# A convolution in fast tap products: the first layer of the first group skewed over eight input buffers, and the next group's first layer spread over more leaves

## The edit

- The first eight batches get an input buffer each (two that were there, six in the room of the differences, which is not yet used then); their transposed form has two buffers and their float16 parts four (the leaf operands' own ring). All eight are loaded without a wait. Each engine's program for these batches is written as a loop over steps in which the stages of different batches stand side by side: in step i VectorE normalises batch i and splits batch i - 2, TensorE turns batch i - 1 and convolves batch i - 3, ScalarE writes y of batch i - 4. The turning of the tap weights is dealt out anew over these steps.
- The second group's batches are done at leaves 6 to 22, one in every two leaves, in place of 14 to 22, one in every leaf. Its last four batches come first (`batch_of`): they go into the half of the second y room that is free after the table `pair` is last read (leaf 8), the other four into the half that is free after leaf 17.
- For that the y room has the batch as its outermost index. The operands of the differences and their parts are then eight rows of 132 (or 131) words in place of one run of 1056 (or 1055).

The diff, cut to its core (functions that were only moved into the loop are left out):

```diff
-        ys = [carve(r, 0, (PHASES, KD, G, EW))[0] for r in yroom]
-        yflat = [carve(r, 0, (PHASES, CW))[0] for r in yroom]
+        ys = [carve(r, 0, (G, PHASES, KD, EW))[0] for r in yroom]
+        yrows = [carve(r, 0, (G, PHASES, KW))[0] for r in yroom]
         cos = [carve(r, 0, (KD, G, N))[0] for r in yroom]
...
+def batch_of(j):
+
+    return j + 4 - 8 * (j >= 12) if 8 <= j < 16 else j
...
+        after_raw = 4 * KD * 2 * N + 2 * CW
+        first_x = xa + [carve(work_room, after_raw + i * NB * D, (NB, D))[0] for i in range(G - 2)]
+        first_h32 = [h32, carve(work_room, KD * D * TAPS, (KD, N))[0]]
+        first_hh, first_hl = ([t[:, i, :, :].rearrange("p g w -> p (g w)")[:, 0:KD * N].rearrange("p (k n) -> p k n", k=KD)
+                               for i in range(XRING)] for t in (chs, cls))
+        assert KD * D * TAPS + KD * N <= after_raw
+        x_of = lambda j: first_x[j] if j < G else xa[j % 2]
+        h32_of = lambda j: first_h32[j % 2] if j < G else h32
+        hh_of = lambda j: first_hh[j % XRING] if j < G else hh
+        hl_of = lambda j: first_hl[j % XRING] if j < G else hl
         wring = sb("wring", [P, sum(RING_WORDS)], F16)
...
-            wait(sp, turn_ready, KD * (j - 1))
-            sp.sem_inc(loading, 1)
-            sp.dma_start(xa[j % 2][:, :, :], io["x"][j, :, :].rearrange("(j p) d -> p j d", p=P)).then_inc(x_in[j % 2], 16)
+            if j >= G:
+                sp.wait_ge(turn_ready, KD * (j - 1))
+                sp.sem_inc(loading, 1)
+            sp.dma_start(x_of(j)[:, :, :], io["x"][batch_of(j), :, :].rearrange("(j p) d -> p j d", p=P))\
+                .then_inc(first_x_in[j] if j < G else x_in[j % 2], 16)
...
 
-            wait(act, hl_ready, j)
-            wait(act, h_stored, 16 * j)
+            to = h32_of(j)
+            buffer, earlier = stores_of(j)
+            wait(act, hl_ready, j if j >= G else j - 1)
+            wait(act, h_stored[buffer], 16 * earlier)
             for c in range(KD):
                 act.wait_ge(turn_ready, KD * j + c + 1)
-                nc.scalar.activation(h32[:, c, :], turn[c][:, :, :].rearrange("p j r -> p (j r)"), ACT.Copy)\
+                nc.scalar.activation(to[:, c, :], turn[c][:, :, :].rearrange("p j r -> p (j r)"), ACT.Copy)\
                     .then_inc(h32_ready, 1)
             act.wait_ge(h32_ready, KD * (j + 1))
-            act.dma_start(h_by_batch[j, :, :, :], h32[:, :, :]).then_inc(h_stored, 16)
-            wait(act, c1_ready, KD * j)
-            nc.scalar.activation(hh[:, :, :], h32[:, :, :], ACT.Copy).then_inc(hh_ready, 1)
+            act.dma_start(h_by_batch[batch_of(j), :, :, :], to[:, :, :]).then_inc(h_stored[buffer], 16)
+            wait(act, c1_ready, KD * j if j > G else KD * (j - XRING + 1) if j < G else 0)
+            nc.scalar.activation(hh_of(j)[:, :, :], to[:, :, :], ACT.Copy).then_inc(hh_ready, 1)
...
-        def pool_pads(pool, g):
-
-            if g == 1:
-                pool.wait_ge(tap_rest, 18)
+        def pool_pads(pool, g, of):
+
             if g >= 2:
                 for ob in range(KD):
                     pool.wait_ge(stored[ob], 16 * (g - 1))
             for w in (0, EW - 1):
-                last = nc.gpsimd.memset(ys[g % 2][:, :, :, :, w], 0.0)
+                last = nc.gpsimd.memset(ys[g % 2][:, of, :, :, w], 0.0)
             last.then_inc(pad_ready, 1)
...
-            y = yflat[g % 2]
-            w, h, f = slice(0, CW), slice(0, CW - 1), slice(1, CW)
+            y = yrows[g % 2]
+            w, h, f = slice(0, KW), slice(0, KW - 1), slice(1, KW)
             d = ND * g + DIFF0[p]
-            flat = lambda t: t[:, :, :].rearrange("p e w -> p (e w)")
...
-                difference(mix[:, :, :], y[:, 1::4, :], y[:, 3::4, :])
+                difference(mix[:, :, :, :], halves(1), halves(3))
...
-            xh, xl = (t[:, leaf % XRING, :].rearrange("p (k g w) -> p k g w", k=KD, g=G) for t in (chs, cls))
+            xh, xl = (t[:, leaf % XRING, :, :].rearrange("p g (k w) -> p g k w", k=KD) for t in (chs, cls))
...
-                                            x[:, k, :, t:t + E], start=(i == 0), stop=(i == len(steps) - 1))
+                                            x[:, :, k, t:t + E], start=(i == 0), stop=(i == len(steps) - 1))
...
-        diag, at = carve(early, at, (P,))
         sdiag = [None, None]
         sdiag[0], at = carve(early, at, (P,))
         sdiag[1], at = carve(early, at, (P,))
+        diag = [tap_sum[:, 0, ob * P:(ob + 1) * P] for ob in range(KD)]
...
-        shares = [0, 1, 3, 6, 9, 12, 15, 17, 17]
+        shares = [0, 0, 2, 5, 8, 11, 14, 17]
...
-        first_turn = lambda g, q: 14 + q if g == 0 else (3, 6, 8, 11, 13, 16, 18, 20)[q]
-        first_conv1 = lambda g, q: 15 + q if g == 0 else (5, 8, 10, 13, 15, 18, 20, 22)[q]
+        first_turn = lambda g, q: 6 + 2 * q if g == 0 else (3, 6, 8, 11, 13, 16, 18, 20)[q]
+        first_conv1 = lambda g, q: 8 + 2 * q if g == 0 else (5, 8, 10, 13, 15, 18, 20, 22)[q]
...
-        loads_x = lambda g, p: batches(g, p, lambda g, q: first_turn(g, q) - 2 if g == 0 else max(0, first_turn(g, q) - 3))
+        loads_x = lambda g, p: batches(g, p, lambda g, q: max(0, first_turn(g, q) - 3))
...
-            for j in range(2, 4):
-                sp_load(sp, j)
+                for j in (2 + 3 * ob, 3 + 3 * ob, 4 + 3 * ob):
+                    sp_load(sp, j)
...
-                if g + 1 < NGROUP and p == (16 if g == 0 else 5):
-                    pool_pads(pool, g + 1)
+                if g == 0 and p in (8, 16):
+                    pool.wait_ge(tap_rest, p + 1 if p == 8 else 18)
+                    pool_pads(pool, 1, slice(G // 2, G) if p == 8 else slice(0, G // 2))
+                if 0 < g < LAST and p == 5:
+                    pool_pads(pool, g + 1, slice(0, G))
...
-            act_root(act, 0)
-            act_rows(act, 0)
-            act_root(act, 1)
-            act_rows(act, 1)
-            act.wait_ge(s["veps_ready"], 1)
-            nc.scalar.activation(root[:, :, :], veps[:, :, :], ACT.Sqrt).then_inc(s["root_ready"], 1)
-            for q in range(G):
-                act_h_out(act, q)
-                move(shares[q], shares[q + 1])
-                if q + 2 < G:
-                    act_root(act, q + 2)
-                    act_rows(act, q + 2)
-                if q:
-                    act_y_out(act, q - 1)
-            act_tap_high(act, 0)
-            act_tap_high(act, 1)
-            act_y_out(act, G - 1)
+            for i in range(G + 4):
+                if i < G:
+                    act_root(act, i)
+                if 2 <= i < G + 2:
+                    act_h_out(act, i - 2)
+                if i == 1:
+                    act.wait_ge(s["veps_ready"], 1)
+                    nc.scalar.activation(root[:, :, :], veps[:, :, :], ACT.Sqrt).then_inc(s["root_ready"], 1)
+                if 2 <= i <= len(shares):
+                    for c in range(shares[i - 2], shares[i - 1]):
+                        act.wait_ge(s["turned"], KD + c + 1)
+                        nc.scalar.activation(moves[c][1], wt_bank[(KD + c) % KRING][:, :, :], ACT.Copy).then_inc(s["moved"], 1)
+                if i >= 4:
+                    act_y_out(act, i - 4)
+                if i < G:
+                    act_rows(act, i)
+                if i >= G + 1 and i < G + 3:
+                    act_tap_high(act, i - G - 1)
...
+            dve_stats(dve, 0)
+            for i in range(G + 2):
+                if i < G:
+                    dve_norm(dve, i)
+                if i + 1 < G:
+                    dve_stats(dve, i + 1)
+                if i == 0:
+                    batch_norm_roots()
+                if i == 1:
+                    batch_norm_scales()
+                    dve.wait_ge(s["id_in"], 16)
+                    row_power(0)
+                if i >= 2:
+                    dve_split(dve, i - 2)
+                if i == 2:
+                    first_layer_scales()
+                if i == 3:
+                    row_power(1)
+                if i == 4:
+                    output_bound()
+...
-                if g:
-                    for j in stats(g, p):
-                        dve_stats(dve, j)
+                for j in stats(g, p):
+                    dve_stats(dve, j)
...
-                    for j in stats(g, p):
-                        dve_stats(dve, j)
...
-            for q in range(G):
-                scaled_turns(shares[q], shares[q + 1])
-                if q + 1 < G:
-                    pe_turn(pe, q + 1)
-                if q == 0:
-                    pe.wait_ge(s["row_ready"], KD)
+            for i in range(1, G + 3):
+                if i <= G:
+                    pe_turn(pe, i - 1)
+                if i == 1:
+                    for ob in range(KD):
+                        pe.wait_ge(s["diag_ready"], ob + 1)
+                        nc.tensor.matmul(bound_row[:, ob, :], ones[:, :], diag[ob], start=True, stop=True)\
```

(171 more changed lines are left out.)

80 lines of the change are left out of this document (26 added, 54 removed).

## The program it belongs to

```python
h = relu(layernorm(x))                                  # (32, 512, 256)
xc = transpose(h, (0, 2, 1))                            # channels, positions
c = relu(bn1(conv1d(xc, conv1_w, pad=0)))               # 256 -> 256, one tap (the "first layer")
c = bn2(conv1d(c, conv2_w, pad=8))                      # 256 -> 256, 17 taps
x_conv = transpose(relu(c + xc), (0, 2, 1))
# then: A = exp(-distance) * adj, messages, A @ messages, and a GRU cell
# with x_conv and the messages as input and h as state; out = x + cell
```

## The kernel as it stood

| | before |
|---|---|
| median of 3 | 2080.78 us (2080.16 to 2081.78) |
| the profiled execution: time, span | 2081.3 us, 2079.5 us |
| TensorE busy | 1919.5 us (92%) |
| VectorE busy | 1615.1 us (78%) |
| ScalarE busy | 1019.0 us (49%) |
| GpSimd busy | 620.0 us (30%) |
| mean granted TensorE clock | 0.965 |

### Profiler output for the unedited kernel

The page is one execution under the profiler, slowest core; times in us unless marked ns, Lnnn a source line. Parts: engine busy times, 40 slices in busy tenths (PEclk is TensorE's granted clock), DMA queues, the critical chain, the costliest instruction groups (busy, mean ns, idle before and its releaser), DMA issues.

```text
span 2079.5 us, 27771 instructions
## 1 busy us (share of the span) xinstructions
PE 1919.5 (92%) x9114; PEld 950.8 (46%) x9114; DVE 1615.1 (78%) x2162; ACT 1019.0 (49%) x1458; POOL 620.0 (30%) x347
## 2 busy tenths in 40 slices
PE   3769846899999999999899999999999999999997
PEld 2434422344444444444454545455454545455453
DVE  6269965777968895897688888888888888888885
ACT  3453345534743463134555555555555555555553
POOL 1033411344354454443212222222212122222222
PEclk9789978899999999999999999999999999999999
DMA  4212222264336335533544536353544546353541
GB/s 161 81 61 86 96 91 91 87 217 137 138 129 215 123 130 178 161 93 111 140 97 86 110 72 121 68 114 74 108 89 92 102 80 120 64 119 71 111 81 21
DMA packets 264942, 224.88 MB, mean 108 GB/s; under 512 B 142550, under 2 KB 225387, under 8 KB 264619
## 3 DMA queue, kind: packets, MB, share of 16 engines
q1 hardware_dynamic: 247210, 190.19, 37.1%
q10 hardware_dynamic: 17024, 33.56, 4.4%
q0 software_dynamic: 640, 0.28, 0.1%
HBM read 157.39 MB, written 66.59 MB: 108 GB/s over the span
## 4 chain that ended last, share of the span: by engine, by line
PE 51%; DVE 0%; ACT 0%; POOL 0%; issue 0%; POOLq 0%; DVEq 0%; ACTq 0%
PE pg L1709 36%; PE px L1752 8%; PE pu L1729 4%; PE pu L1719 2%; PE pu L1742 1%; POOL al L1382 0%; DVE ex L1617 0%; DVE mg L1605 0%; ACT ah L1470 0%; POOLq L1219 0%; ACT L1465 0%; DVE mg L1602 0%; ACT ex L1465 0%; ACT lin_right L1452 0%; ACT sf L1449 0%
## 5 line engine op out<-in xcount | busy, mean ns | idle before, releaser
L472 PE MATMUL kp<-chs,wring 128*128 128x512 f16 x1984 | 610.5, 386 | 16.4 <-POOL cls L391 9.2
L391 POOL TENSOR_TENSOR cls<-work_room,chs 128x1055 f16<-128x1055 f32 (+1 forms) x104 | 282.4, 2717 | 450.5 <-ACT chs L385 450.2
L472 PE MATMUL kp<-cls,wring 128*128 128x512 f16 x992 | 382.5, 386 | 0.0
L1382 POOL TENSOR_TENSOR al<-ex,ah 128x512 f16<-128x512 f32 x128 | 163.9, 1280 | 599.4 <-ACT ah L1470 599.4
L472 PEld LDWEIGHTS kp<-chs,wring 128*128 128x128 f16 x1984 | 195.8, 99 | 257.2 <-issue 25.8
L1709 PE MATMUL pg<-ch,y_room 128*128 128x512 f16 x768 | 259.7, 379 | 0.0
L1709 PE MATMUL pg<-nh,y_room 128*128 128x512 f16 x768 | 259.7, 379 | 0.0
L385 ACT ACTIVATE chs<-work_room 128x1055 f16<-128x1055 f32 (+1 forms) x104 | 112.6, 1082 | 257.7 <-PE kp L472 140.5
L1617 DVE SCALAR_TENSOR_TENSOR ex<-ex,mask_t 128x512 f32<-128x512 f32 x128 | 137.9, 1078 | 49.4 <-ACT ex L1465 45.2
L406 DVE TENSOR_TENSOR work_room<-work_room 128x1055 f32<-128x1055 f32 (+2 forms) x88 | 172.1, 1956 | 0.8
L337 PE MATMUL c1p<-side,w1h 128*128 128x512 f16 x256 | 94.3, 456 | 84.5 <-DVE side L328 59.4
(11 more groups left out here) (254 smaller groups left out, 3480.0 us busy)
## 6 DMA issues: line engine op xcount, KB each, us to landing
wring<-tap_scratch SPq DMA_DIRECT2D x57, 512.0 KB, 3.5
wring<-tap_scratch SPq DMA_DIRECT2D x24, 768.0 KB, 4.4
side<-in_x SPq DMA_DIRECT2D x32, 512.0 KB, 4.7
h_scratch<-side ACTq DMA_DIRECT2D x32, 512.0 KB, 2.8
conv_scratch<-y_room ACTq DMA_DIRECT2D x8, 2048.0 KB, 10.6
spare<-h_scratch SPq DMA_DIRECT2D x32, 512.0 KB, 5.3
spare<-in_adj SPq DMA_DIRECT2D x64, 256.0 KB, 6.6
out_t<-in_x SPq DMA_DIRECT2D x128, 128.0 KB, 3.0
```

The source lines that it names most:

```text
L391: nc.gpsimd.tensor_tensor(cls[:, leaf % XRING, 0:n], source(leaf), chs[:, leaf % XRING, 0:n], ALU.subtract)\
L472: last = nc.tensor.matmul(kp[(2 * leaf + ob) % KRING][:, :, :], w[:, t, k, ob * P:(ob + 1) * P], x[:, k, :, t:t + E], start=(i == 0), stop ...
L1382: nc.gpsimd.tensor_tensor(al[m % 2][:, :], ex[m % 2][:, :], ah[m % 2][:, :], ALU.subtract)\
```

## Forecast, written ahead of the run

It took TensorE as full in the later groups, so savings in the first 400 us reach the end: 2081 - 24 (first product) - 35 (first group's stage) = 2022 us, put at 2024 us, range 2000 to 2050.

## On the chip

Faster: a run takes 3.7% less time than it did.

| | before | after |
|---|---|---|
| median of 4 | 2081.02 us (2080.16 to 2081.78) | 2004.48 us (2004.06 to 2005.6) |
| ratio | | 0.9634, 95% interval 0.9618 to 0.9649 |
| span of the profiled execution | 2079.5 us | 2002.2 us |

What follows compares the result with a forecast made beforehand.

Steps and rivals of the forecast that it cites:

- The first product starts 24 us earlier: Up to 133 us, skew and eight input buffers overlap the first-layer round; 40% of TensorE's 60 us idle saved, 18 to 30.
- the chain ahead of the first convolution would stay serial: At the kernel's start, the chain before the first convolution is not overlapped; a limit on the 60 us gain, no separate size.
- The first group's stage goes from 267 to 232 us: First group's products: four batches moved before 260 us, 88 us in place of 140 after it; 35 us less.
- VectorE sets the pace: Before 260 us VectorE is busy 119.95 of 127 us; four batches moved there lengthen that stretch by 17 us.
- What is saved before the later groups reaches the end almost whole: Later groups: TensorE is busy 40.00 of 40 us, so earlier savings should reach the end almost whole.
- The operands' new layout costs nothing: Later groups: rows of 132 words replace flat passes; VectorE has slack (29.92 and 38.88 of 40 us busy), so nothing counted.
- The forecast way to a longer time: All four groups: strided VectorE passes run twice as long, some 70 us more each, about 2140 us; slower given 0.04.

## Review

### Why the prediction was right in direction and short in size

The main cause of the 76.5 us is that two holes in the first 430 us closed, in which TensorE had waited for single batches of the first layer to go round the engines. Skewing the first eight batches moved the first product from 140.7 to 99.5 us; with the skew alone undone it started at 139.6 us and the kernel took 2043.98 us. Spreading the second group's batches over leaves 6 to 22 shortened the first group's stage, from its first product to the end of the second group's first, from 287.2 to 240.3 us; with that alone undone the stage took 290.2 us and the kernel 2053.56 us. Behind it TensorE has few gaps (busy 1635.4 of the last 1662.4 us; before 1625.0 of 1651.6), so both came through to the end, less 10.8 us that the new order of TensorE's operands cost in the later groups.

The prediction was 2024 us (2000 to 2050): -24 for the first product, -35 for the stage, nothing for the layout. The measured terms are -41.2, -46.9 and +10.8. Step by step:

- *The first product starts 24 us earlier (18 to 30), 40% of TensorE's 60 us idle.* The mechanism was right, the size too small: it was 41.2 us. The stretch ended at 140.7 us, not at 133, so the hole was 67.3 us; in after it is 99.5 - 64.8 = 34.7 us, 32.6 less. The other 8.6 us are TensorE's own work, 73.4 us before and 64.8 after for the same 304 instructions, as the granted clock rose from 0.86 to 0.96: the 96 matmuls of the first layer were busy 31.54 us before and 23.70 after. With the skew alone undone they were busy 31.93 us again, at 0.85. The prediction took TensorE's 73.4 us as fixed. That the chain ahead of the first convolution would stay serial was right: it ends even later (first matmul of the first layer at 42.3 us, before at 32.1), but from there to the first product it takes 57 us in place of 109.
- *On the clock*, before, idle stretches and half-rate stretches go together (40 to 60 us: TensorE busy 7.64 of 20 us, granted clock 0.57; the two levels are 1.2 and 2.4 GHz). The Trainium skill, "TensorE: Matmul & The Clock Gate", section "What's actually happening", states that the clock is gated by how busy the array has been; the trace agrees: after the 4.3 us idle ahead of the first product its matmuls start 0.43 us apart, and later 0.22.
- *The first group's stage goes from 267 to 232 us.* The 232 us were met (232.1 from the first product to the second group's first matmul), but partly by luck. Wrong was the length before: the second group was taken to start at 400 us, where TensorE becomes full, but the matmuls from 400 to 420 us were still the first group's last leaves, and the first product was put 7 us early. By the same marks the stage had taken 279 us, so it lost 47 us and not 35. The mechanism (batches moved to leaves where TensorE need not wait for their splits) was right: the wait for the splits fell from 59.4 to 12.5 us. A full engine does not tell which stage it works for.
- *VectorE sets the pace.* The busy times fit, though no run changed VectorE's work alone: it works 218.2 us in the stage against 220.7 before, and fills 94% of it in place of 79%. In the stage's first half, to 220 us, TensorE is as full as VectorE (113.20 and 113.63 of 120.5 us). The stage cannot become much shorter without taking work from VectorE.
- *What is saved before the later groups reaches the end almost whole.* Of 88.1 us, 77.3 did.
- *The operands' new layout costs nothing, since VectorE has slack.* This step failed. VectorE's passes were not slower (a pass over 2112 words of y took 3010 ns, before 3045; all 128 passes took 261.9 us, before 267.1), but the layout was also that of TensorE's operands, and TensorE had no slack at all in the later groups (busy 40.00 of 40 us, a row that the prediction itself used). The second and the third group took 194.3 us each in place of 190.4; with only the operands' order put back it took 190.4 again and the kernel 1990.06 us, 14.4 less. So the change as made leaves 14 us on the table, nearly all of it after the second group's start.
- *The forecast way to a longer time* (strided passes twice as long on VectorE, some 70 us more in each group) did not happen, as the 3010 ns show.

### What to carry to other kernels

Where one item after another goes round several engines, count the round, not the busy times: a skew of three or four items, over more buffers and with earlier loads, let three half-idle engines work side by side and brought 41 us; the buffers and the early loads by themselves brought 1, the skew and the buffers without the early loads 36. Work put between other work belongs where the pacing engine can take it evenly: with one batch in every two leaves TensorE waited 12.5 us for the batches' splits, with one in every leaf about 57 us. A layout changed for one engine's sake is to be priced on every reader, first on the one that has no slack; here the copy that makes the operand could have kept the old order for nothing.

### What the runs showed of the hardware

A 512-column float16 matmul whose moving operand is eight rows of 64 words took on the mean 5.2 ns longer with rows 132 words apart than with rows 66 words apart (3.9 us over the 744 product matmuls of a group, TensorE without a gap and at a granted clock of 1.00 in both).

The row step alone is not the cause: what it costs hangs on where the rows start. A product's tap and input half shift that start, and the traces tell the products apart by their order. Mean time from one start to the next in the second and third groups, with the start of the rows counted in words from the start of the operand's place in its ring:

| where the rows start | rows 66 apart (before) | rows 132 apart (after) |
|---|---|---|
| at an odd word (the second tap) | 222.5 ns | 228.5 ns |
| at an even word, each a multiple of 4 | does not occur | 215.5 ns |
| at an even word, each 2 past a multiple of 4 | does not occur | 225.5 ns |
| at an even word, the two kinds in turn | 215.8 ns | does not occur |

With the operands' old order put back into the changed kernel the values are those of before (222.5 and 215.9 ns). In the trace of after, two products whose rows start at multiples of 4 take 0.43 us to the start of the next one (456.23 to 456.66 us), and two at odd words 0.46 us (458.01 to 458.47 us):

```profile
456.23 0.38 PE L507 MATMUL kp<-chs,wring 128*128 128x512 f16 x1
456.45 0.38 PE L507 MATMUL kp<-cls,wring 128*128 128x512 f16 x1
456.66 0.60 PE L507 MATMUL kp<-chs,wring 128*128 128x512 f16 x2
```

```profile
458.01 0.62 PE L507 MATMUL kp<-chs,wring 128*128 128x512 f16 x2
458.47 0.39 PE L507 MATMUL kp<-cls,wring 128*128 128x512 f16 x1
```

So 28% of the products paid nothing for the wide step. An operand laid out so that all rows start at a multiple of 4 words was not tried.

First-layer matmuls over 512 words in one run take as long as the best products: in the trace of before, one starts at 463.07 us and the third after it at 463.72 us, which is 0.217 us for each. The Trainium skill, "TensorE: Matmul & The Clock Gate", section "Back-to-back issue gap", states N/2.4 + 2.5 ns for what it calls the isolated gap, 215.8 ns for 512 columns, and about 131 ns for a sustained stream. The stream measured here agrees with the first figure and not with the second.

The Trainium skill, "SBUF — State Buffer", section "Door 1: The DMA port swizzle", states that SBUF has lines of 16 bytes and that each access which crosses to a new one pays. By an estimate from that figure, eight runs of 128 bytes that lie 4 bytes apart touch 66 such lines, if the place in the ring starts on one, and eight that lie 136 bytes apart 68 to 72; the mean difference measured has that sign. The count alone does not give the values: the 66 belong to 215.8 ns and to 222.5, and 72 belong to 225.5 and to 228.5. Why the start matters stays open.
